# Linear attention: compact state, scores of the next tile issued ahead of the last values, carried part in two groups

## The chip, the cores and the metric

The kernel runs on one core of one Trainium2 chip. The metric is device time in microseconds (us) of one execution of the whole program. The program has four layers in a row (a mixed local and linear attention with a gate, a mixture of experts, a delta-rule attention and a channel mix). The change touches only the linear attention of the first layer, a stretch of some 330 us.

## The reference

The input is x of 2 batches x 1024 tokens x 128 features, 16 heads of 8 features. The part that matters is a causal linear attention in chunks, run five times on the same queries: once on keys and values themselves, and once for each of four levels on block means of them (blocks of 2, 4, 8 and 16 tokens) that went through a small matrix per level.

```python
qp, kp = phi(q), phi(k)                       # phi(x) = elu(x) + 1
def step(carry, inp):                         # one chunk of tokens
    s_kv, s_k = carry                         # 8 x 8 per head, 8 per head
    ...
    out = q_c @ s_kv + causal(q_c @ k_c.T) @ v_c
    norm = q_c . s_k + causal sums of q_c . k_c
    out = out / max(norm, 1e-6)
    return (s_kv + k_c.T @ v_c, s_k + sum(k_c)), out
glob = linear(q, k, v)
for lvl in range(4):
    glob = glob + softmax(haar_scale)[lvl] * linear(q, mean(k, 2**(lvl+1)) @ Wk[lvl].T, mean(v, ...) @ Wv[lvl].T)
```

A value of 1 is put beside the 8 features of every head (9 columns, `DE`), so that numerator and norm come out of the same matrix products.

## The kernel before

Everything is written out by hand: each engine has its own list of instructions in program order, and semaphores tie them together. The linear stage works through 16 tiles of 128 tokens (`NT`, two chunks of 64 tokens each, `c` = 0 and 1), and in a tile through 5 levels (`LV`, `l`). Two halves of heads (`hh`) per level give 10 steps `s` = 2l + hh per tile. All of it is fp32; TensorE runs an fp32 product as two records, so a matmul of the code is two rows of the trace ("x8" is 4 matmuls).

On TensorE (`linear_pe`) a tile has five kinds of work:

- **prep** (`prep_pe`, L459 to L468, pieces `i` = 0 to 6): projections and block means of the next tile's keys and values. ScalarE (`prep_act`) and VectorE (`prep_dve`, L527) turn them into `KF` (keys, both as they lie and turned) and `V9` (values with the column of ones).
- **scores** (L560, 4 matmuls of 64 x 64 weights and 512 columns): keys times queries of one level, into PSUM banks 0 and 1, one per `hh`. They wait until VectorE has read the last scores out of these banks (`d_A`).
- **mask** on VectorE (L640, 128 x 512): the causal mask times the scores of one step, into one of four buffers `AT`.
- **carried** part (L576, 4 matmuls with 72 columns, per level): queries times the state `SB` of the chunks before, into the output banks 2 (levels 0 to 2) and 3 (levels 3 and 4). It waits for `d_Sb`, and at the start of a tile for `d_quo`, the division of the tile before, which reads the same banks.
- **values** (L584, 8 matmuls with 18 columns per step): masked scores times `V9`, added into the output banks.
- **state** (L546, twice per tile, 5 matmuls with 128 x 128 weights and 144 columns): keys times values of one chunk, added up in PSUM banks 4 and 5. Of the 128 x 144 products of a level only the blocks on the diagonal (a head with itself) are wanted; VectorE (L630, two instructions) multiplies them with a head mask into `SB`.

After the last values of a tile VectorE divides (`finish`, L649 to L659, six instructions in four dependent steps), and later sums the levels (`collect`, L665).

The order around the boundary of two tiles, before: TensorE runs the last values of tile j, then state(j+1, 0), scores(j+1, level 0), prep pieces 0 and 1, scores(j+1, level 1), carried and values of level 0. VectorE runs mask 9 of tile j, `finish(j)`, the state of (j+1, 0), masks 0 and 1 of tile j+1, `collect(j)`, mask 2 and so on.

```python
            for j in range(NT):
                state(j, 0)
                scores(j, 0)
                for l in range(LV):
                    ...                        # prep pieces 2l, 2l + 1 of tile j + 1
                    if l + 1 < LV:
                        scores(j, l + 1)
                    values(j, 2 * l)           # begins with the carried part of level l
                    values(j, 2 * l + 1)
                    if l == 2:
                        state(j, 1)
```

## Time and profile before

| | |
|---|---|
| runs of the kernel before | 953.19 and 943.04 us, median 948.12 us |
| the profiled execution | 955.05 us, of which its span 953.2 us |
| TensorE | 70% busy with matmuls, mean granted clock 0.839 |
| VectorE | 68% busy |
| ScalarE, GpSimd | 40%, 30% busy |
| chain of work that ended last | TensorE 56%, VectorE 22%, issue 13%, GpSimd 4%, ScalarE 3% |

The stretch of the linear stage goes from about 172 us (first L546) to 504 us (last L584). The view by groups and the timeline give starts in microseconds from the span's start. Matmuls of one line that follow each other are merged into one row with their count; the length of such a row contains the tail of its last matmul, so that the cost of a piece is read from the start of its row to the start of the next. A bracket [0.43 <-DVE arena L640] says that the engine stood idle for 0.43 us before the row, and what ended it.

### The profile page before, as it was taken

The page shows a single profiled execution, that of the slowest core. Times are in us where ns is not written, and L with a number is a line of the kernel's source. Part 1 is how long each engine was busy: PE and PEld are TensorE (multiplying, and loading weights), DVE is VectorE, ACT ScalarE, POOL GpSimd, SP SyncE. Part 2 cuts the span into 40 slices and gives each one's busy share as a digit, 9 for nine tenths or more (in the row PEclk, how much of TensorE's full clock was granted, in tenths as well). Part 3 has the DMA queues.
Part 4 walks back from the last instruction along what each step waited for, and adds up shares of the span by engine and source line. Part 5 has one row for each costly group of instructions (what it writes and reads, how often), then busy time and mean ns, then how long its engine had stood idle before and what let it go on. Part 6 is the DMA issues. An engine that isn't in the chain of part 4 may idle for free.

```text
span 953.2 us, 21693 instructions
## 1 busy us (share of the span) xinstructions
PE 670.6 (70%) x9058; PEld 489.2 (51%) x9058; DVE 643.8 (68%) x1263; ACT 378.5 (40%) x905; POOL 287.3 (30%) x276
## 2 busy tenths in 40 slices
PE   3899999899999999999998789985500000000576
PEld 2688886676666766667766655564400000000564
DVE  6277774466655666655652764356999999899876
ACT  2566665432333332333303311225565454444034
POOL 6456664000000000000002000310478878787310
PEclk9999999999999999999979769998755555555587
DMA  4100000000000000000000004000000000000001
GB/s 181 21 8 10 14 14 13 1 1 2 11 4 2 2 12 3 2 1 2 2 1 2 1 1 90 1 1 1 2 0 0 1 0 0 1 0 0 1 1 44
DMA packets 8065, 10.97 MB, mean 12 GB/s; under 512 B 1296, under 2 KB 5648, under 8 KB 7840
## 3 DMA queue, kind: packets, MB, share of 16 engines
q1 hardware_dynamic: 7968, 9.60, 3.9%
q8 instruction: 71, 1.16, 0.5%
q14 instruction: 26, 0.21, 0.1%
HBM read 6.41 MB, written 1.08 MB: 8 GB/s over the span
## 4 chain that ended last, share of the span: by engine, by line
PE 56%; DVE 22%; issue 13%; POOL 4%; ACT 3%; DMA 0%; DVEq 0%; SPq 0%; POOLq 0%; ACTq 0%
PE PS L584 8%; PE PS L560 7%; PE PS L459 5%; PE PS L355 4%; PE PS L343 3%; PE PS L329 3%; PE PS L576 3%; PE PS L546 3%; PE PS L707 3%; DVE arena L640 2%; PE PS L466 2%; PE PS L720 2%; PE PS L293 2%; DVE arena L1257 2%; DVE arena L1265 1%
## 5 line engine op out<-in xcount | busy, mean ns | idle before, releaser
L640 DVE TENSOR_TENSOR arena<-PS,C 128x512 f32<-128x512 f32 x160 | 105.6, 686 | 100.7 <-PE PS L560 100.7
L924 PE MATMUL PS<-arena 64*64 64x8 f32 x112 | 8.4, 256 | 196.7 <-DVE arena L1309 192.7
L1041 ACT ACTIVATE arena<-arena 128x128 f32<-128x128 f32 x256 | 81.7, 390 | 94.7 <-DVE arena L1265 94.7
L924 PEld LDWEIGHTS PS<-arena 64*64 64x64 f32 x112 | 7.1, 212 | 199.4 <-DVE arena L1277 194.2
L1539 POOL TENSOR_TENSOR arena<-arena 128x512 f32<-128x512 f32 x4 | 5.0, 1271 | 340.9 <-PE PS L584 340.9
L560 PE MATMUL PS<-arena 64*64 64x512 f32 x640 | 89.8, 632 | 7.9 <-DVE arena L640 7.9
L584 PE MATMUL PS<-arena 128*64 128x18 f32 x2560 | 89.0, 212 | 0.0
L1127 POOL TENSOR_TENSOR arena<-arena 128x1024 f32<-128x1024 f32 x32 | 75.2, 2350 | 42.0 <-DVE arena L1265 42.0
L584 PEld LDWEIGHTS PS<-arena 128*64 128x64 f32 x2560 | 85.7, 141 | 0.5
L417 POOL TENSOR_TENSOR arena<-arena 128x512 f32<-128x512 f32 x64 | 66.6, 1041 | 52.9 <-DVE arena L400 48.0
L490 ACT ACTIVATE arena<-PS 128x512 f32<-128x512 f32 (+1 forms) x48 | 23.5, 524 | 137.7 <-PE PS L461 85.5
L391 DVE TENSOR_TENSOR arena<-PS,C 128x512 f32<-128x512 f32 x64 | 43.8, 686 | 23.9 <-PE PS L329 23.9
L576 PEld LDWEIGHTS PS<-arena 128*64 128x64 f32 x640 | 27.1, 138 | 53.5 <-issue 40.5
L1257 DVE TENSOR_REDUCE arena<-arena 128x64 f32<-128x576 f32 x64 | 48.2, 753 | 7.0 <-DVE arena L1253 0.5
L425 ACT ACTIVATE arena<-PS 128x512 f32<-128x512 f32 x64 | 38.2, 597 | 34.6 <-PE PS L343 32.8
L546 PE MATMUL PS<-arena 128*128 128x144 f32 x320 | 49.8, 305 | 1.9 <-ACT arena L515 1.9
L1265 DVE TENSOR_TENSOR arena<-arena,PS 128x512 f32<-128x512 f32 x64 | 44.1, 689 | 5.6
L1259 DVE TENSOR_TENSOR PS<-arena,PS 128x512 f32<-128x512 f32 x64 | 44.6, 696 | 2.2
L1253 DVE TENSOR_TENSOR arena<-arena,PS 128x512 f32<-128x512 f32 x64 | 43.9, 686 | 2.4
L546 PEld LDWEIGHTS PS<-arena 128*128 128x128 f32 x320 | 42.7, 196 | 3.0 <-issue 2.1
L400 DVE TENSOR_REDUCE arena<-arena 128x4 f32<-128x512 f32 x64 | 43.2, 676 | 0.0
L808 POOL TENSOR_TENSOR arena<-arena 128x512 f32<-128x512 f32 x8 | 10.1, 1267 | 109.4 <-ACT arena L858 109.4
(251 smaller groups left out, 1553.4 us busy)
## 6 DMA issues: line engine op xcount, KB each, us to landing
W<-wpack SPq DMA_DIRECT2D x1, 2532.5 KB, 10.4
arena<-arena SPq DMA_DIRECT2D x128, 16.0 KB
arena<-carry_in SPq DMA_DIRECT2D x4, 512.0 KB, 8.5
X<-x SPq DMA_DIRECT2D x4, 256.0 KB, 3.7
out<-X SPq DMA_DIRECT2D x4, 256.0 KB, 2.3
C<-cpack SPq DMA_DIRECT2D x1, 529.0 KB, 5.5
wk<-wkT SPq DMA_DIRECT2D x1, 64.0 KB, 10.3
wv<-wvT SPq DMA_DIRECT2D x1, 64.0 KB, 10.5
```

Source lines behind the costliest of these rows:

```text
L417: e.tensor_tensor(s, s, rowmax[:, u % 4, :].rearrange("p (h o) -> p h o", o=1).to_broadcast([P, 4, P]), ALU.subtract).then_inc(c_sub, 1)
L459: mm = lambda c, a, b: e.matmul(bank[:, c * P:(c + 1) * P], a, b, start=True, stop=True, skip_group_check=True)
L546: m = e.matmul(bank_of(STATE, l), KF[j % 2][:, 1, l, :], V9[j % 2][:, c, l, :], start=first, stop=True, skip_group_check=True)
L560: m = e.matmul(PS[CH * c:CH * c + CH, hh, :], KF[j % 2][r, 0, l, CH * c:CH * c + CH], qbd[(j // 4) % 2][r, 8 * hh:8 * hh + 8, t0:t0 + CH], ...
L576: e.matmul(bank_of(OUT, l, slice(CH * p, CH * p + CH))[:, c * HE // 2:(c + 1) * HE // 2], qf[:, t0:t0 + CH], SB[:, k % 4, l, :].rearrange( ...
L584: m = e.matmul(bank_of(OUT, l, r).rearrange("p (c a e) -> p c a e", c=2, e=DE)[:, :, hd // 2, :], AT[n % 4][:, h * CH:(h + 1) * CH], V9[j ...
L640: e.tensor_tensor(AT[n % 4].rearrange("p (h t) -> p h t", h=8), PS[:, n % 2, :].rearrange("p (h t) -> p h t", h=8), tri.to_broadcast([P, 8 ...
L1041: e.activation(Ra[:, cols], Rs[(t - 1) % 4][:, cols], ACT.Copy, scale=alp[:, t, h:h + 1]).then_inc(l_Ra, 1)
L1127: e.tensor_tensor(rq.rearrange("p (n c d) -> p n c d", c=2 * DH, d=DH), ring_[:, r0 * RC:(r0 + 2) * RC].rearrange("p (n c d) -> p n c d", ...
L1257: e.tensor_reduce(rx, rkb[par], AX, ALU.add).then_inc(l_x, 1)
L1259: e.tensor_tensor(state(ro), bc(rx.rearrange("p (h c o) -> p h c o", h=LH, o=1), [P, LH, 2 * DH, DH]), keys_at(2, t), ALU.mult).then_inc(l ...
L1265: e.tensor_tensor(Rs[t % 4], Ra, ro, ALU.add).then_inc(l_R, 1)
```

## The change

Four edits, all in the linear stage.

**Compact state.** The state's matmul is cut by groups `g` of 4 heads: 4 matmuls per level with 32 columns of weights and 36 columns of values, each into its own 32 partitions of PSUM, so 20 matmuls instead of 5, in bank 4 alone (5 x 36 = 180 columns). VectorE spreads the 180 columns over the 4 groups and multiplies with a mask `gmask` [128 x 144], prepared once, in one instruction of 720 columns in place of two of 432 and 288. `d_Sb` counts once per chunk.

**Carried part.** It is issued for all levels of an output bank at once: at step 0 with 3 x 72 columns, at step 6 with 2 x 72 columns; 8 matmuls per tile instead of 20.

**Next scores ahead.** scores(j+1, level 0) moves from behind state(j+1, 0) to the place between the values of steps 8 and 9 of tile j, with the waits for the next tile's keys and values (`d_phi`, `d_v9`) ahead of it.

**Masks ahead of the division.** VectorE does masks 0 and 1 of tile j+1 right behind mask 9 of tile j, and only then `finish(j)`, the state (j+1, 0), masks 2 and 3, `collect(j)`, mask 4 on. The semaphores of the division are joined into one (`d_div`), with the same order.

On TensorE, from the scores of level 4 of one tile to the scores of level 1 of the next (L560 scores, L576 carried, L584 values, L546 state, L461 and L459 prep), before:

```order
L560 MATMUL PS<-arena 64x512 x4
L576 MATMUL PS<-arena 64x72 x4
L584 MATMUL PS<-arena 64x2x9 x16
L576 MATMUL PS<-arena 64x72 x4
L584 MATMUL PS<-arena 64x2x9 x16
L546 MATMUL PS<-arena 128x144 x5
L560 MATMUL PS<-arena 64x512 x4
L461 MATMUL PS<-wk,hT 128x512
L459 MATMUL PS<-wk,hT 128x128
L459 MATMUL PS<-wv,hT 128x128
L560 MATMUL PS<-arena 64x512 x4
```

The same place now (L562 scores, L579 carried, L587 values, L547 state, L462 and L460 prep):

```order
L562 MATMUL PS<-arena 64x512 x4
L579 MATMUL PS<-arena 64x2x72 x4
L587 MATMUL PS<-arena 64x2x9 x24
L562 MATMUL PS<-arena 64x512 x4
L587 MATMUL PS<-arena 64x2x9 x8
L547 MATMUL PS<-arena 32x36 x20
L462 MATMUL PS<-wk,hT 128x512
L460 MATMUL PS<-wk,hT 128x128
L460 MATMUL PS<-wv,hT 128x128
L562 MATMUL PS<-arena 64x512 x4
```

The next tile's first scores stand ahead of the last 8 values and of the state, one carried part of two levels stands ahead of 24 values, and the state is 20 small matmuls.

On VectorE, from the last mask of a tile to `collect` (L640 mask, L649 to L659 division, L630 state, L665 collect), before:

```order
L640 TENSOR_TENSOR arena<-PS,C 128x512
L649 TENSOR_SCALAR arena<-PS 128x48
L649 TENSOR_SCALAR arena<-PS 128x32
L651 RECIPROCAL arena<-arena 128x80
L653 TENSOR_TENSOR arena<-arena,hsw 128x80
L659 TENSOR_TENSOR arena<-PS,arena 128x384
L659 TENSOR_TENSOR arena<-PS,arena 128x256
L630 TENSOR_TENSOR arena<-PS,C 128x432
L630 TENSOR_TENSOR arena<-PS,C 128x288
L640 TENSOR_TENSOR arena<-PS,C 128x512 x2
L665 TENSOR_REDUCE arena<-arena 128x128
```

The same place now (L643 mask, L652 to L662 division, L633 state, L668 collect):

```order
L643 TENSOR_TENSOR arena<-PS,C 128x512 x3
L652 TENSOR_SCALAR arena<-PS 128x48
L652 TENSOR_SCALAR arena<-PS 128x32
L654 RECIPROCAL arena<-arena 128x80
L656 TENSOR_TENSOR arena<-arena,hsw 128x80
L662 TENSOR_TENSOR arena<-PS,arena 128x384
L662 TENSOR_TENSOR arena<-PS,arena 128x256
L633 TENSOR_TENSOR arena<-PS,gmask 128x720
L643 TENSOR_TENSOR arena<-PS,C 128x512 x2
L668 TENSOR_REDUCE arena<-arena 128x128
```

Two masks moved from behind the division and the state to ahead of them, and the state is one instruction.

The core of the diff (the new semaphore names, and the division with its joined semaphore, are left out):

```diff
+        gmask = sb("gmask", [P, NH * DE])
...
@@ -527,7 +528,6 @@
             e.scalar_tensor_tensor(kf, ephi[:, i, 0:n].rearrange("p (l n) -> p l n", n=P), 1.0, kf,
                                    ALU.min, ALU.add).then_inc(d_phi, 1)
 
-        STATE = [(4, 0, 3), (5, 3, 5)]
         OUT = [(2, 0, 3), (3, 3, 5)]
         HE = NH * DE
 
@@ -540,11 +540,13 @@
             def state(j, c):
                 k = 2 * j + c
                 if k > 0:
-                    e.wait_ge(d_Sb, 2 * k)
+                    e.wait_ge(d_Sb, k)
+                first = j % (NT // NB) == 0 and c == 0
                 for l in range(LV):
-                    first = j % (NT // NB) == 0 and c == 0 and l in (0, 3)
-                    m = e.matmul(bank_of(STATE, l), KF[j % 2][:, 1, l, :], V9[j % 2][:, c, l, :],
-                                 start=first, stop=True, skip_group_check=True)
+                    for g in range(4):
+                        m = e.matmul(PS[32 * g:32 * g + 32, 4, 4 * DE * l:4 * DE * (l + 1)],
+                                     KF[j % 2][:, 1, l, 32 * g:32 * g + 32], V9[j % 2][:, c, l, 4 * DE * g:4 * DE * (g + 1)],
+                                     start=(first and l == 0), stop=True, skip_group_check=True)
                 m.then_inc(d_st, 1)
 
             def scores(j, l):
@@ -567,15 +569,16 @@
                 n = 10 * j + s
                 if s == 0 and j > 0:
                     e.wait_ge(d_quo, 2 * j)
-                if hh == 0:
+                if s in (0, 6):
+                    bk, a, b = OUT[s // 6]
                     for c in range(2):
                         k = 2 * j + c
-                        e.wait_ge(d_Sb, 2 * k)
+                        e.wait_ge(d_Sb, k)
                         t0 = j * P + CH * c
                         for p in range(2):
-                            e.matmul(bank_of(OUT, l, slice(CH * p, CH * p + CH))[:, c * HE // 2:(c + 1) * HE // 2],
+                            e.matmul(PS[CH * p:CH * p + CH, bk, 0:(b - a) * HE].rearrange("q (l c n) -> q l c n", c=2, n=HE // 2)[:, :, c, :],
                                      qf[:, t0:t0 + CH],
-                                     SB[:, k % 4, l, :].rearrange("q (a p e) -> q p a e", p=2, e=DE)[:, p, :, :],
+                                     SB[:, k % 4, a:b, :].rearrange("q l (a p e) -> q p (l a) e", p=2, e=DE)[:, p, :, :],
                                      start=(c == 0), stop=False, skip_group_check=True)
                 e.wait_ge(d_A, n + 1)
                 for h in range(8):
@@ -595,9 +598,9 @@
             e.wait_ge(v9_ones, 2)
             e.wait_ge(d_phi, 3)
             e.wait_ge(d_v9, 4)
+            scores(0, 0)
             for j in range(NT):
                 state(j, 0)
-                scores(j, 0)
                 for l in range(LV):
                     for i in range(2 * l, min(2 * l + 2, 7)):
                         if j + 1 < NT:
@@ -605,12 +608,13 @@
                     if l + 1 < LV:
                         scores(j, l + 1)
                     values(j, 2 * l)
+                    if l + 1 == LV and j + 1 < NT:
+                        e.wait_ge(d_phi, 3 * (j + 2))
+                        e.wait_ge(d_v9, 4 * (j + 2))
+                        scores(j + 1, 0)
                     values(j, 2 * l + 1)
                     if l == 2:
                         state(j, 1)
-                if j + 1 < NT:
-                    e.wait_ge(d_phi, 3 * (j + 2))
-                    e.wait_ge(d_v9, 4 * (j + 2))
 
         tri = cst("tri").rearrange("p (o t) -> p o t", o=1)
         smask = cst("hmask").rearrange("p (h o) -> p h o", o=1)
@@ -622,15 +626,14 @@
                 e.wait_ge(d_st, k + 1)
                 if k >= 4:
                     e.wait_ge(d_av, 5 * (k - 3) + 5)
-                for bk, a, b in STATE:
-                    o = SB[:, (k + 1) % 4, a:b, :]
-                    if c == 1 and (j + 1) % (NT // NB) == 0:
-                        e.memset(o, 0.0).then_inc(d_Sb, 1)
-                    else:
-                        e.tensor_tensor(o.rearrange("p l (h e) -> p l h e", e=DE),
-                                        PS[:, bk, 0:(b - a) * HE].rearrange("p (l h e) -> p l h e", l=b - a, e=DE),
-                                        smask.rearrange("p (l h) o -> p l h o", l=1).to_broadcast([P, b - a, NH, DE]),
-                                        ALU.mult).then_inc(d_Sb, 1)
+                o = SB[:, (k + 1) % 4, :, :]
+                if c == 1 and (j + 1) % (NT // NB) == 0:
+                    e.memset(o, 0.0).then_inc(d_Sb, 1)
+                else:
+                    e.tensor_tensor(o.rearrange("p l (g n) -> p l g n", g=4),
+                                    PS[:, 4, 0:LV * 4 * DE].rearrange("p (l g n) -> p l g n", l=LV, g=1).to_broadcast([P, LV, 4, 4 * DE]),
+                                    gmask.rearrange("p (l g n) -> p l g n", l=1, g=4).to_broadcast([P, LV, 4, 4 * DE]),
+                                    ALU.mult).then_inc(d_Sb, 1)
 
             def mask(j, s):
                 n = 10 * j + s
@@ -666,21 +669,28 @@
 
             e.wait_ge(zeroed, 4)
             e.wait_ge(v9_ones, 2)
+            e.tensor_copy(gmask.rearrange("p (h e) -> p h e", e=DE), smask.to_broadcast([P, NH, DE])).then_inc(d_mask, 1)
             for i in range(3):
                 prep_dve(e, 0, i)
+            e.wait_ge(d_mask, 1)
+            mask(0, 0)
+            mask(0, 1)
             for j in range(NT):
+                if j > 0:
+                    finish(j - 1)
                 state(j, 0)
-                mask(j, 0)
-                for s in range(10):
-                    if s + 1 < 10:
-                        mask(j, s + 1)
-                    if s == 0 and j > 0:
+                for s in range(2, 10):
+                    mask(j, s)
+                    if s == 3 and j > 0:
                         collect(j - 1)
-                    if s in (5, 6, 7) and j + 1 < NT:
-                        prep_dve(e, j + 1, s - 5)
-                    if s == 6:
+                    if s in (6, 7, 8) and j + 1 < NT:
+                        prep_dve(e, j + 1, s - 6)
+                    if s == 7:
                         state(j, 1)
-                finish(j)
+                if j + 1 < NT:
+                    mask(j + 1, 0)
+                    mask(j + 1, 1)
+            finish(NT - 1)
             collect(NT - 1)
 
 
```

## Rows read from the trace of the kernel before

**Rows 1.** Stretches: length, busy us (count) of PE, PEld, DVE, ACT, POOL, clock, DMA.

```profile
202.00:480.00 278.00, 272.43 (x4000) 192.79 (x4001) 174.96 (x323) 89.49 (x235) 0.00 (x0) 1.00 0.02 4
486.00:499.60 13.60, 13.60 (x150) 9.83 (x146) 4.29 (x7) 0.00 (x0) 0.00 (x0) 0.51 0.01 2
```

**Rows 2.** Groups by line, 202 to 480 us: count | busy, mean ns | idle, releaser.

```profile
L560 PE MATMUL PS<-arena 64*64 64x512 f32 x544 | 74.1, 615 | 5.6 <-DVE arena L640 5.6
```

**Rows 3.** Timeline of TensorE around a tile's end: start, length, line.

```profile
300.52 1.09 PE L560 MATMUL PS<-arena 64*64 64x512 f32 x8 [0.43 <-DVE arena L640]
...
310.88 1.49 PE L546 MATMUL PS<-arena 128*128 128x144 f32 x10
312.21 0.83 PE L459 MATMUL PS<-arena,C 128*128 128x128 f32 x6
312.97 1.09 PE L560 MATMUL PS<-arena 64*64 64x512 f32 x8
313.99 0.49 PE L576 MATMUL PS<-arena 128*64 128x72 f32 x8
314.31 1.06 PE L584 MATMUL PS<-arena 128*64 128x18 f32 x32
315.21 0.46 PE L576 MATMUL PS<-arena 128*64 128x72 f32 x8
...
316.61 1.49 PE L546 MATMUL PS<-arena 128*128 128x144 f32 x10
318.04 1.09 PE L560 MATMUL PS<-arena 64*64 64x512 f32 x8
319.06 1.12 PE L461 MATMUL PS<-wk,hT 128*128 128x512 f32 x2
...
321.05 1.09 PE L560 MATMUL PS<-arena 64*64 64x512 f32 x8 [0.43 <-DVE arena L640]
...
322.39 1.06 PE L584 MATMUL PS<-arena 128*64 128x18 f32 x32
323.38 1.12 PE L466 MATMUL PS<-wv,hT 128*128 128x512 f32 x2
```

**Rows 4.** Timeline of VectorE around the same place.

```profile
314.09 0.69 DVE L640 TENSOR_TENSOR arena<-PS,C 128x512 f32<-128x512 f32 x1 [0.71 <-PE PS L560]
...
315.30 0.68 DVE L640 TENSOR_TENSOR arena<-PS,C 128x512 f32<-128x512 f32 x1
316.73 0.30 DVE L649 TENSOR_SCALAR arena<-PS 128x48 f32<-128x48 f32 x2 [0.75 <-PE PS L584]
...
318.84 0.96 DVE L630 TENSOR_TENSOR arena<-PS,C 128x432 f32<-128x432 f32 x2
319.72 1.28 DVE L640 TENSOR_TENSOR arena<-PS,C 128x512 f32<-128x512 f32 x2
```

**Rows 5.** Timeline of TensorE elsewhere: matmuls with 64 columns of weights, 128 moving.

```profile
567.48 1.09 PE L727 MATMUL PS<-C,arena 128*64 128x128 f32 x16
568.50 1.12 PE L720 MATMUL PS<-hT,W 128*128 128x512 f32 x2
```

**Rows 6.** Stretch with L904 alone: 32 columns of weights, 96 moving; PE, PEld, clock, DMA.

```profile
653.90:658.00 4.10, 4.10 (x128) 3.91 (x128) 1.00 0.02 4
```

**Rows 7.** Groups by line and form: the state on VectorE, count | busy, mean ns.

```profile
L630 DVE TENSOR_TENSOR arena<-PS,C 128x432 f32<-128x432 f32 x11 | 6.6, 602 | 2.6 <-PE PS L546 2.6
L630 DVE TENSOR_TENSOR arena<-PS,C 128x288 f32<-128x288 f32 x11 | 4.9, 448 | 0.0
```

**Rows 8.** Timeline of TensorE in the last tile, which has no prep.

```profile
485.30 1.09 PE L560 MATMUL PS<-arena 64*64 64x512 f32 x8 [1.93 <-DVE arena L640]
...
486.85 1.84 PE L584 MATMUL PS<-arena 128*64 128x18 f32 x32
488.62 1.98 PE L560 MATMUL PS<-arena 64*64 64x512 f32 x8
...
497.06 2.77 PE L546 MATMUL PS<-arena 128*128 128x144 f32 x10
```

More of the change, by code:

```diff
@@ L213, in program @@
             sem("c_" + n) for n in ("S", "add", "max", "sub", "P", "T", "PT", "O", "rec", "loc"))
-        d_u, d_kvw, d_e, d_phi, d_v9 = (sem("d_" + n) for n in ("u", "kvw", "e", "phi", "v9"))
-        d_st, d_Sb, d_S, d_A, d_av, d_den, d_rden, d_rw, d_quo, d_glob = (
-            sem("d_" + n) for n in ("st", "Sb", "S", "A", "av", "den", "rden", "rw", "quo", "glob"))
+        d_u, d_kvw, d_e, d_phi, d_v9, d_mask = (sem("d_" + n) for n in ("u", "kvw", "e", "phi", "v9", "mask"))
+        d_st, d_Sb, d_S, d_A, d_av, d_div, d_quo, d_glob = (
+            sem("d_" + n) for n in ("st", "Sb", "S", "A", "av", "div", "quo", "glob"))
         e_diff, e_dT, e_dTs, e_g, e_gh, e_al, e_alpha, e_mix, e_mT, e_mTs, e_out = (
@@ L648, in finish @@
                     o = PS[:, bk, 0:(b - a) * HE].rearrange("p (l h e) -> p l h e", l=b - a, e=DE)
-                    e.tensor_scalar(den[:, 0, a:b, :], o[:, :, :, DH], EPS_LIN, None, ALU.max).then_inc(d_den, 1)
-                e.wait_ge(d_den, 2 * j + 2)
-                e.reciprocal(den[:, 1, :, :], den[:, 0, :, :]).then_inc(d_rden, 1)
-                e.wait_ge(d_rden, j + 1)
+                    e.tensor_scalar(den[:, 0, a:b, :], o[:, :, :, DH], EPS_LIN, None, ALU.max).then_inc(d_div, 1)
+                e.wait_ge(d_div, 4 * j + 2)
+                e.reciprocal(den[:, 1, :, :], den[:, 0, :, :]).then_inc(d_div, 1)
+                e.wait_ge(d_div, 4 * j + 3)
                 e.tensor_tensor(den[:, 2, :, :], den[:, 1, :, :],
                                 hsw[:, 0:LV].rearrange("p (l o) -> p l o", o=1).to_broadcast([P, LV, NH]),
-                                ALU.mult).then_inc(d_rw, 1)
-                e.wait_ge(d_rw, j + 1)
+                                ALU.mult).then_inc(d_div, 1)
+                e.wait_ge(d_div, 4 * j + 4)
                 for bk, a, b in OUT:
```

## The prediction, made before the changed kernel was run

> **What bounds the kernel now.** I read the stretches first, to see which engine the linear stage waits for. From 202 to 480 us TensorE is busy 272.4 of 278.0 us at the full clock, while VectorE is busy 175.0 and ScalarE 89.5 [rows 1]. So the stage is TensorE's own length plus the little that it waits. The groups by line say where it waits: the scores L560 stand idle for 5.6 us in this stretch, all of it for the masks L640 [rows 2]. Then the two timelines of one tile's end, side by side. The tiles are alike: one takes 321.05 - 300.52 = 20.53 us, from the scores of level 1 to the next ones [rows 3]. On TensorE [rows 3] the scores of level 1 start at 321.05 after 0.43 us of idleness; 13 tiles lie in the stretch, and 13 x 0.43 is the 5.6 us. On VectorE [rows 4] the reason is seen: the division starts at 316.73, when the last values are done, the state follows at 318.84, the first two masks only at 319.72, and the scores of level 1 need the banks that these masks free.
>
> The sum is made against the profiled execution, 955.05 us (span 953.2 and 1.85 around it). It is the longest of the three executions known (943.04, 953.19, 955.05, mean 950.4).
>
> **The boundary of two tiles.** Before, from the scores of level 4 (312.97) to those of level 1 of the next tile (321.05) it is 8.08 us [rows 3]. I build the same stretch again in the new order.
>
> - Scores of level 4: 313.99 - 312.97 = 1.02 us [rows 3].
> - The carried part of two levels, 4 matmuls with 144 columns. The trace has no such form. With 72 columns, 4 take 314.31 - 313.99 = 0.32 us [rows 3]; with the same 64 columns of weights and 128 moving, 8 take 568.50 - 567.48 = 1.02, so 4 take 0.51 [rows 5]. The line through both gives 0.57 us for 144 and 0.81 for 216. Bounds: no dearer than level by level (0.64 and 0.96), no cheaper than 0.51 for 144 and, with no cost at all for what is beyond 128 columns, 0.51 for 216.
> - 24 values: 16 take 0.99 (322.39 to 323.38) or 0.90 (314.31 to 315.21) [rows 3], so 1.35 to 1.49. That ends at 2.94 to 3.08 us.
> - The next scores must wait for mask 9, whose bank they take. It ends at 315.30 + 0.68 = 315.98, which is 3.01 after the scores of level 4 [rows 3, 4], and its predecessors on VectorE stand as before. With 0.06 for the semaphore the scores start at 3.07 and end at 4.09. So the wait for mask 9, which the last values have now, moves to the scores and costs nothing more.
> - 8 values, 0.50: 4.59.
> - The compact state, the term that is least known: 20 matmuls are 40 records instead of 10. The nearest row is L904, also with 32 columns of weights and 4 column groups, and more columns moving: 128 records in 4.10 us, 32 ns each [rows 6]. The values, with 64 columns of weights and only 18 moving, take 0.99/32 = 31 ns [rows 3]. That forms so different cost the same says that the record is the price, not the columns: 40 x 31 = 1.24 us. The state before takes 312.21 - 310.88 = 1.33 [rows 3]. Bounds: 1.33/4 = 0.33 if the four column groups ran fully side by side, 1.28 at L904's price, and 0.2 more at the worst for draining the array on either side. I take 1.24, next to the two rows, and 0.1 for the changes of tiling: the state followed by scores takes 318.04 - 316.61 = 1.43 against 1.33 [rows 3], so one such change is about 0.1. End: 5.93.
> - Prep 0 and 1: from 319.06 to where the idleness begins, 321.05 - 0.43 = 320.62, is 1.56 [rows 3]: 7.49.
>
> On entering the scores of level 1 nothing should wait: the masks 0 and 1 start 0.10 after the first scores (as mask 8 did, 314.09 after 313.99), at 4.19, and are through 1.28 later at 5.47 [rows 4]. The boundary takes 7.49 instead of 8.08, 0.59 less, in 14 tiles (the fifteenth, into the last tile, has no prep): **8.3 us**.
>
> The Trainium skill, "TensorEngine Tiling (Array Packing)", key properties, says that changing the tiling mode drains TensorE; my 0.1 is its size in the rows, and the new order has two more such changes per tile.
>
> **Is the division late instead?** It now stands behind the two masks, and behind it stands the state for VectorE's own queue; the carried part at step 0 waits for both. The division starts at 5.47 and lasts until the state starts, 318.84 - 316.73 = 2.11 [rows 4]: 7.58. The state as one instruction: 432 columns take 602 ns and 288 take 448 [rows 7], a line that gives 0.91 us for 720; bounds 0.6 (no dearer than 432) and 0.96 (the two of before in one row [rows 4]). It ends at 8.5. TensorE is through with the scores of level 1 at 7.49 + 1.02 = 8.51, then the first chunk's two carried matmuls run 0.4 us, and only the second chunk's need this state, at 8.9. The cover is 0.35 to 0.4 us; it is the least that I found. Behind it are masks 2 and 3 and the sum of levels, with prep 2 and 3 on TensorE meanwhile.
>
> **The rest of a tile.** Carried: level 0 costs 0.81 in place of 0.32, levels 1 and 2 are gone (0.64), so 0.15 less (levels 3 and 4 are in the boundary). The second state: 1.24 and 0.1 for one more change of tiling against 1.33, nothing. 16 x 0.15 = **2.4 us**.
>
> **The last tile** has no prep to hide masks, and the scores wait 1.93 us [rows 8]. Now the masks run during the last values and the state, but the division is in the open: TensorE, through with the state at 5.93 and with the scores of level 1 at 6.95, waits until 7.64 for the division and until 8.56 for the state. That is 1.2 us, and I count **0.4 us** of gain, as values come later. The mask `gmask` is made once, 144 columns, about 0.3 us (slope of [rows 7]) before VectorE's first key work, when it waits anyway: nothing; 0.3 if not hidden.
>
> Sum: 8.3 + 2.4 + 0.4 = 11.1 us. On the profiled execution's own time that is 944 us, on the median of the two runs 937, on the mean of the three 939.3. I give **939 us**.
>
> **Rivals.**
>
> 1. *The wait comes back one step on* (the change does not do what it says): the division and the state end later than TensorE needs them. For it: the cover of 0.35 us is shorter than any single term's doubt. Against it: this happens only if the prep, scores and values of the boundary are faster than in [rows 3], or the 720 columns dearer. It decides once the state ends 0.4 us later. If the 0.59 per boundary is lost, 2.8 remain: 947 us.
> 2. *The clock falls in each tile* (the slower side). Between prep 6 and the next prep 0 TensorE will have only scores, carried, values and the compact state, 5.9 us in one piece, where the full-array state cut that piece before. What speaks for it: in the last tile, without prep, the clock fell to half (1.2 GHz, 0.51 granted) after the wait, and stayed there from 486.0 to 499.6 while TensorE was busy all the time with just such work [rows 1]; it was back after the full-array state at 497.06 [rows 8]. Against it: there a 1.93 us wait came first, and here there is none. Price: 16 values and one set of scores at half clock cost 1.84 - 1.06 and 1.98 - 1.09 more [rows 3, 8], 1.7 us per tile, 15 tiles: 25 us, 964 us. It eats the gain from the seventh such tile on.
> 3. *The compact state is worth its small size.* If the four column groups ran side by side: at 0.33 us per state each second state of a tile saves 1.0 us (16 in all), and the first only the 0.35 us of cover above (5), before the division binds: 939 - 21 = 918 us. Against it: L904 has the same 32 columns of weights and still takes 32 ns per record [rows 6]. The Trainium skill, "TensorEngine Tiling (Array Packing)", theoretical speedup, gives up to 4x where the small dimension is 32; the row bears out no such factor.
> 4. *The last tile keeps its clock*, since its longest wait is 0.9 us instead of 1.93. At full clock three sets of values save 0.78 each, two of scores 0.89, the state 1.28 (2.77 against 1.49 [rows 3, 8]) and the carried parts some 0.8: about 6 us, 933 us.
>
> **How the numbers follow.** Chances: the forecast 0.55, rival 1 0.14, rival 2 0.08, rival 3 0.08, rival 4 0.15. The range leaves out the far ends of rivals 2 and 3: 924 to 952, and within it lie the doubts of the baseline (943 to 955 for one kernel), of the state (1.34 at worst, 3 us over 32 states) and of the carried part. A measurement of this kernel can tell about 2% from no change, which is 929 to 967 around the median. Faster than that: rival 3, a half of rival 4 and an edge of the forecast, 0.17. Slower: the upper end of rival 2, 0.03. Within: 0.80.
>
> **What would show it.** A tile of about 19.8 us, scores to scores, in place of 20.53. No idleness ahead of the scores of level 1, and mask 0 and 1 ahead of the division on VectorE. The state's row 1.2 to 1.35 us long from its start to the next; far less would speak for rival 3. Idleness ahead of the carried part would be rival 1, granted clock below 1.00 between 202 and 480 us rival 2, a granted clock near 1 in the last tile rival 4. The prediction is wrong if the compact state costs far from 31 ns per record, or if the carried part's 216 columns cost more than three times 72.

## The result, and the profile after

The changed kernel takes 920.26 us (median of 11 runs, 916.17 to 927.56), the kernel before 951.95 us (median of 10). The ratio is 0.9679, with a 95% interval of 0.9643 to 0.9715; between the medians it is 31.7 us less. The prediction, 939 us with a range of 924 to 952, expected a third of that. The profiled executions stand at 955.05 us before and 921.1 us after, 34 us apart.

The timeline of TensorE in the changed kernel, around a tile's end, which answers to [rows 3]:

```profile
299.65 0.57 PE L547 MATMUL PS<-arena 128*32 128x36 f32 x40
300.15 0.94 PE L460 MATMUL PS<-arena,C 128*128 128x128 f32 x6
301.01 1.09 PE L562 MATMUL PS<-arena 64*64 64x512 f32 x8
302.03 0.75 PE L579 MATMUL PS<-arena 128*64 128x144 f32 x8
302.61 1.53 PE L587 MATMUL PS<-arena 128*64 128x18 f32 x48
304.18 1.09 PE L562 MATMUL PS<-arena 64*64 64x512 f32 x8
305.20 0.65 PE L587 MATMUL PS<-arena 128*64 128x18 f32 x16
305.77 0.57 PE L547 MATMUL PS<-arena 128*32 128x36 f32 x40
306.27 1.12 PE L462 MATMUL PS<-wk,hT 128*128 128x512 f32 x2
...
307.77 1.09 PE L562 MATMUL PS<-arena 64*64 64x512 f32 x8
308.79 1.38 PE L579 MATMUL PS<-arena 128*64 128x216 f32 x8
310.00 1.06 PE L587 MATMUL PS<-arena 128*64 128x18 f32 x32
...
326.72 1.09 PE L562 MATMUL PS<-arena 64*64 64x512 f32 x8
```

From the scores of level 4 (301.01) to those of level 1 (307.77) it is now 6.76 us, against 8.08 before and 7.49 forecast. The idleness ahead of the scores of level 1 is gone. The state lasts 306.27 - 305.77 = 0.50 us, against 1.33 before and 1.34 forecast with its change of tiling: this is the miss. (The change of tiling falls on the prep behind it: the 6 records of L460 last 301.01 - 300.15 = 0.86 us, against 312.97 - 312.21 = 0.76 before [rows 3]. So a compact state saves about 0.73 us, not 0.83.) The carried part of two levels takes 302.61 - 302.03 = 0.58, forecast 0.57. But the one of three levels takes 310.00 - 308.79 = 1.21, forecast 0.81.

VectorE at the same place, which answers to [rows 4]:

```profile
305.29 1.29 DVE L643 TENSOR_TENSOR arena<-PS,C 128x512 f32<-128x512 f32 x2 [1.26 <-PE PS L562]
306.50 0.30 DVE L652 TENSOR_SCALAR arena<-PS 128x48 f32<-128x48 f32 x2
...
308.59 0.90 DVE L633 TENSOR_TENSOR arena<-PS,gmask 128x720 f32<-128x720 f32 x1
309.41 1.28 DVE L643 TENSOR_TENSOR arena<-PS,C 128x512 f32<-128x512 f32 x2
```

The two masks come first, 0.09 us after the scores that feed them end (305.20); the division follows, and the state ends at 308.59 + 0.90 = 309.49. One instruction of 720 columns takes 0.90 us, forecast 0.91. The second chunk's carried matmuls wait for it, which makes the row of L579 long (the first of the two further versions below takes them out of this wait).

The stretches of the changed kernel (columns as in [rows 1]) and its groups by line from 202 to 440 us:

```profile
202.00:440.00 238.00, 235.63 (x4184) 155.82 (x4187) 159.60 (x280) 82.38 (x217) 0.00 (x0) 1.00 0.02 5
451.90:470.50 18.60, 16.73 (x378) 10.80 (x378) 13.63 (x23) 1.48 (x4) 0.00 (x0) 1.00 0.01 3
```

```profile
L562 PE MATMUL PS<-arena 64*64 64x512 f32 x508 | 69.3, 614 | 0.7
```

The clock stays at 1.00 in the steady tiles, and in the last tile too (451.9 to 470.5), where it had been 0.51 before [rows 1]. The scores idle for 0.7 us in these 238 us, against 5.6 in 278 us before [rows 2].

Where the 34 us went, from starts in the two timelines (in brackets; the stage starts with L546 before and with L562 now, and ends where the row behind the last values starts):

| stretch | before | after | less |
|---|---|---|---|
| start of the stage to level 1 of tile 0 | 5.54 (171.81 to 177.35) | 4.42 (171.76 to 176.18) | 1.1 |
| 14 tiles, level 1 to level 1 | 14 x 20.53 (to 464.76) | 14 x 18.83 (to 439.85) | 23.7 |
| tile 14, level 1 to level 4 | 12.45 (to 477.21) | 12.06 (to 451.91) | 0.4 |
| tile 14, level 4, to the end of the stage | 26.15 (to 503.36) | 18.54 (to 470.45) | 7.6 |
| the rest of the program | | | 1.1 |

### The profile page after: what moved, and what is told of

Its sections match the earlier page's. It is cut to its first block, busy times and chain, and to the rows that moved or that the text cites. A ratio compares the mean times of both kernels' runs of the same rounds, so it can differ in the third digit from the quotient of the medians.

```text
span 919.2 us, 22815 instructions
## 1 busy us (share of the span) xinstructions
PE 640.4 (70%) x9634; PEld 454.8 (49%) x9634; DVE 637.9 (69%) x1232; ACT 379.6 (41%) x905; POOL 286.4 (31%) x276
## 4 chain that ended last, share of the span: by engine, by line
PE 56%; DVE 22%; issue 13%; POOL 5%; ACT 3%; DMA 1%; SPq 0%; DVEq 0%; POOLq 0%; ACTq 0%
PE PS L587 9%; PE PS L562 7%; PE PS L460 5%; PE PS L356 4%; PE PS L344 4%; PE PS L330 4%; PE PS L717 3%; PE PS L579 2%; PE PS L467 2%; PE PS L294 2%; PE PS L730 2%; DVE arena L1267 2%; DVE arena L1275 2%; DVE PS L1269 1%; POOL arena L1154 1%
## 5 line engine op out<-in xcount | busy, mean ns | idle before, releaser
L643 DVE TENSOR_TENSOR arena<-PS,C 128x512 f32<-128x512 f32 x160 | 105.6, 686 | 98.4 <-PE PS L562 98.4
L587 PEld LDWEIGHTS PS<-arena 128*64 128x64 f32 x2560 | 83.6, 138 | 40.0 <-issue 38.1
L562 PE MATMUL PS<-arena 64*64 64x512 f32 x640 | 88.0, 620 | 3.5 <-ACT arena L516 2.0
L587 PE MATMUL PS<-arena 128*64 128x18 f32 x2560 | 87.2, 211 | 0.0
L356 PE MATMUL PS<-arena 128*64 128x9 f32 x1024 | 42.2, 207 | 0.1
L430 ACT ACTIVATE arena<-arena 128x512 f32<-128x512 f32 x64 | 40.1, 626 | 5.2 <-POOL arena L418 5.0
L356 PEld LDWEIGHTS PS<-arena 128*64 128x64 f32 x1024 | 36.3, 137 | 10.9 <-issue 10.7
```

The lines of the kernel that those rows point to most:

```text
L356: m = e.matmul(PS[CH * (h % 2):CH * (h % 2) + CH, 6 + j % 2, o:o + DE], probT[u % 2][:, hh * P + CH * c:hh * P + CH * c + CH], v9l[:, 2 * ...
L562: m = e.matmul(PS[CH * c:CH * c + CH, hh, :], KF[j % 2][r, 0, l, CH * c:CH * c + CH], qbd[(j // 4) % 2][r, 8 * hh:8 * hh + 8, t0:t0 + CH], ...
L587: m = e.matmul(bank_of(OUT, l, r).rearrange("p (c a e) -> p c a e", c=2, e=DE)[:, :, hd // 2, :], AT[n % 4][:, h * CH:(h + 1) * CH], V9[j ...
L643: e.tensor_tensor(AT[n % 4].rearrange("p (h t) -> p h t", h=8), PS[:, n % 2, :].rearrange("p (h t) -> p h t", h=8), tri.to_broadcast([P, 8 ...
```

## Experiments

Two theories stood against each other. **Size**: the compact state costs what its small matmuls cost, and is most of the gain. **Order**: the state costs about what was forecast, and the moves of scores and masks, with the last tile's clock, are the gain.

### The compact state alone

The kernel before with the compact state of the diff above, its instruction on VectorE and its mask; nothing moved:

```diff
-                    m = e.matmul(bank_of(STATE, l), KF[j % 2][:, 1, l, :], V9[j % 2][:, c, l, :],
+                    for g in range(4):
+                        m = e.matmul(PS[32 * g:32 * g + 32, 4, 4 * DE * l:4 * DE * (l + 1)],
+                                     KF[j % 2][:, 1, l, 32 * g:32 * g + 32], V9[j % 2][:, c, l, 4 * DE * g:4 * DE * (g + 1)],
...
```

> The kernel before with the compact state alone (its matmuls, its one instruction on VectorE, the mask prepared once); order and carried part as before. Size theory: a compact state lasts 0.50 us instead of 1.33, as in the changed kernel. The second state of a tile saves 0.83 x 16 = 13 us; the first saves nothing, because the division, the state and two masks on VectorE (2.1 + 0.9 + 1.2 us behind the last values) end at the same time as before, and the wait ahead of the scores of level 1 grows from 0.43 to about 1.2 us: 952 - 13 to 15 = 937 to 939 us, ratio about 0.985. If the edits simply added up, 32 x 0.83 = 27 us would go: 925 us, ratio 0.972. Order theory (most of the gain comes from the new order): under 5 us.

Measured: 934.3 us, ratio 0.9805 (0.9781 to 0.9830), 18.6 us less. TensorE around a tile's end (scores L563, state L548):

```profile
303.67 1.09 PE L563 MATMUL PS<-arena 64*64 64x512 f32 x8
...
307.31 0.57 PE L548 MATMUL PS<-arena 128*32 128x36 f32 x40
307.82 1.09 PE L563 MATMUL PS<-arena 64*64 64x512 f32 x8
...
311.69 1.09 PE L563 MATMUL PS<-arena 64*64 64x512 f32 x8 [1.28 <-DVE arena L642]
...
323.41 1.09 PE L563 MATMUL PS<-arena 64*64 64x512 f32 x8
```

The state is 0.8 us shorter, and the wait behind it grows from 0.43 to 1.28: the boundary takes 311.69 - 303.67 = 8.02 us, as before (8.08). The first state's saving is lost to VectorE's chain of division, state and masks; the second's is kept (a tile takes 323.41 - 303.67 = 19.74 us). This is the size theory, down to the wait. The sum is some 4 us more than expected; in the profiled execution 2.5 of them are the start of the stage, 3.0 us to the scores of level 1 of tile 0 instead of 5.5, which this time ran at the full clock. The clock of that start differs between the profiled executions (full here and with the new order alone, half in the kernel before and the changed one), so the runs are better compared by their tiles; a table at the end of the experiments does it.

### The new order with the old state

The changed kernel with the state of before, on TensorE and on VectorE:

```diff
-                    for g in range(4):
...
+                    m = e.matmul(bank_of(STATE, l), KF[j % 2][:, 1, l, :], V9[j % 2][:, c, l, :],
+                                 start=first, stop=True, skip_group_check=True)
```

> The changed kernel with the state of before (5 matmuls of 128 x 144 in two banks, two instructions on VectorE); the new order and the grouped carried part stay. Size theory: the second state of a tile costs 0.83 us more, the first 0.83 less the wait of about 0.35 that the carried part now has for the state: 1.2 to 1.3 us per tile, 20 us, so about 940 us; 946 if the last tile also loses its clock. Order theory: within 5 us of the changed kernel, 920 to 925.

Measured: 936.92 us, ratio 0.9839 (0.9810 to 0.9868), 16 us less than before. TensorE (scores L561, state L547, carried L578):

```profile
308.28 1.09 PE L561 MATMUL PS<-arena 64*64 64x512 f32 x8
...
313.04 1.49 PE L547 MATMUL PS<-arena 128*128 128x144 f32 x10
314.37 1.02 PE L462 MATMUL PS<-wk,hT 128*128 128x512 f32 x2
...
315.77 1.09 PE L561 MATMUL PS<-arena 64*64 64x512 f32 x8
316.79 1.02 PE L578 MATMUL PS<-arena 128*64 128x216 f32 x8
317.63 1.06 PE L586 MATMUL PS<-arena 128*64 128x18 f32 x32
```

The boundary is 315.77 - 308.28 = 7.49 us, the forecast's figure, since a state of 1.33 is what the forecast had put there. The carried part of three levels takes 0.84: no wait, the cover of 0.35 us holds. So the sum of the order's part was forecast well, and with the compact state the wait appears because TensorE is 0.73 us earlier (6.76 against 7.49) at the same chain of VectorE. The time is 3 us under the expected 940. In the tiles the state is worth 19.95 - 18.83 = 1.12 us on average, not the expected 1.2 to 1.3, because the prep behind a compact state is 0.1 us longer.

### What a narrow matmul costs

Two of the seven rows in the changed kernel, one contiguous, one with a stride:

```diff
+            ww, ws = w("WqT"), W[:, 0:2048].rearrange("p (n c) -> p n c", c=64)
+            wm = w("WklT")
...
+            for r in range(20):
+                for g in range(4):
+                    e.matmul(PS[32 * g:32 * g + 32, 5, 0:36], ww[:, 32 * g:32 * g + 32], wm[:, 0:36], start=True, stop=True, skip_group_check=True)
...
+            for r in range(20):
+                for g in range(4):
+                    e.matmul(PS[32 * g:32 * g + 32, 5, 0:36], ws[:, :, 4 * (r % 4) + g], wm[:, 0:36], start=True, stop=True, skip_group_check=True)
...
```

> The changed kernel with seven rows of matmuls added behind the linear stage, 80 matmuls (160 records) each, on constants, results unused; only the rows' lengths are read. Weights of 32 columns, contiguous, with 36, 96 and 9 moving columns; weights of 32 columns a stride of 64 elements apart, with 36 and 96; weights of 64 columns with 36 and 18. Record theory (the prediction's: the record is the price): every row takes 160 x 31 ns = 5.0 us. Size theory: 36 columns take 2.0 us (12.5 ns per record as in the changed kernel), 96 columns 3.7 us, 64 columns of weights 4.6 to 5.0 us. If L904's 32 ns came from its strided weights, the strided rows take 5 us with 96 and with 36 columns; if from its 96 columns, the contiguous row of 96 takes 5 us.

The longest unbroken row of each form (weights by the second number: 32 or 64 columns; L1660, L1663 and L1672 contiguous, L1666 and L1669 with a stride):

```profile
469.59 1.56 PE L1660 MATMUL PS<-W 128*32 128x36 f32 x159
...
473.86 2.76 PE L1663 MATMUL PS<-W 128*32 128x96 f32 x124 [2.00 <-issue]
...
477.89 2.98 PE L1666 MATMUL PS<-W 128*32 128x36 f32 x128 [1.19 <-issue]
...
485.40 1.54 PE L1669 MATMUL PS<-W 128*32 128x96 f32 x54 [0.42 <-issue]
...
488.87 0.98 PE L1672 MATMUL PS<-W 128*32 128x9 f32 x95 [1.12 <-issue]
...
492.61 6.94 PE L1675 MATMUL PS<-W 128*64 128x36 f32 x126 [1.47 <-issue]
...
499.37 8.80 PE L1678 MATMUL PS<-W 128*64 128x18 f32 x159
```

Less the tail of one matmul (0.2 to 0.3 us), a record costs: 32 contiguous columns of weights with 36 moving 8.6 ns, with 9 moving 8.4, with 96 moving 20; strided weights with 36 moving 21 to 22, with 96 moving 23 to 25. The two rows with 64 columns of weights fell into half clock (granted 0.50 to 0.53) and cost 53 and 54 ns, whether 36 or 18 columns move; for the full clock the values' 31 ns stand [rows 3]. So there is no price per record of 31 ns. The values pay for 64 columns of weights, in two column groups. The delta rule's matmuls L904 [rows 6] have 96 moving columns and weights that lie 64 elements apart, as the code has them there (`tok[:, :, 4 * i + s]`); either alone brings a record to 20 ns or more here. But no row with 32 columns of weights comes to the 5 us (32 ns a record) that would explain L904 in full: that L904 takes 32 ns, and the strided row of 96 columns 23 to 25, stays open. The contiguous rows are cheaper than the size theory had them, too (12.5 and 23 ns). This is one execution.

The Trainium skill, "TensorE: Matmul & The Clock Gate", section "Wait — 56ns, not 53.3ns?", puts start-to-start of matmuls at no less than about 25 ns however small they are. The 8.6 ns differ, with four column groups in turn; the measurement decides.

### Two groups instead of four

In the changed kernel:

```diff
-                    for g in range(4):
+                    for g in range(2):
-                        m = e.matmul(PS[32 * g:32 * g + 32, 4, 4 * DE * l:4 * DE * (l + 1)],
+                        m = e.matmul(PS[64 * g:64 * g + 64, 4, 8 * DE * l:8 * DE * (l + 1)],
...
```

> The changed kernel with the state cut in 2 groups of 8 heads instead of 4 groups of 4: 10 matmuls (20 records) with 64 columns of weights and 72 moving columns, 360 columns of PSUM; VectorE's instruction still writes 720 columns. It has half the records of the compact state. By the record theory it is cheaper (20 x 31 = 0.62 us against a predicted 1.24, and by the measured 12.5 ns per record 0.25 against 0.50). By the size theory a record costs what its weights' columns and moving columns cost on one column group, shared by the groups that run side by side: the carried matmuls of 72 columns take 0.32 us for 8 records, so 20 take about 0.8 us, 0.3 more than the compact state. The second state of a tile then costs 16 x 0.3 = 5 us, the first lies in the wait of 0.36 us: about 925 us, ratio 0.972.

Measured: 922.64 us, ratio 0.9685 (0.9625 to 0.9744); the expected 0.972 lies within. The state's row, and the next one:

```profile
316.60 0.82 PE L547 MATMUL PS<-arena 128*64 128x72 f32 x20
317.36 0.94 PE L460 MATMUL PS<-arena,C 128*128 128x128 f32 x6
```

Half the records take 0.76 us instead of 0.50, so it is not their number that costs. The whole kernel is not distinguishable from the changed one, but a tile is longer, 19.01 us on average against 18.83; its row of three carried levels is 1.04 instead of 1.21 us, so part of the longer state only fills the wait.

### The clock of the last tile

In the kernel before:

```diff
+                    if j == NT - 1 and l == 0:
+                        keep_warm(e, 6, 16)
                     if l + 1 < LV:
                         scores(j, l + 1)
```

> The kernel before with 16 filler matmuls (bf16, 256 columns, 0.11 us each, results unused) in the last tile, ahead of the scores of level 1, where TensorE stood idle for 1.93 us; nothing else. It asks what the clock of the last tile is worth and what lost it. If the wait lost it: the granted clock stays near 1 in the last tile and some 6 us go, 947 us against 953, ratio 0.994. If the light work of that tile loses it by itself: the clock falls all the same and the time stays within 1 us.

Measured: 945.68 us, ratio 0.9940 (0.9909 to 0.9971), as expected. The filler, the scores behind it, and the stretch after:

```profile
479.63 1.92 PE L293 MATMUL PS<-nmaskb,identb 128*128 128x256 bf16 x16
481.62 1.09 PE L560 MATMUL PS<-arena 64*64 64x512 f32 x8
...
482.96 1.06 PE L584 MATMUL PS<-arena 128*64 128x18 f32 x32
```

```profile
484.00:498.00 14.00, 12.36 (x226) 9.11 (x226) 8.16 (x16) 0.00 (x0) 3.94 (x4) 1.00 0.01 2
```

With the idleness filled the clock stays at 1.00, and the values take 1.06 instead of 1.84 [rows 8]. From the last tile's first state to the end of the stage it is 16.64 us (477.19 to 493.83), against 22.50 before (480.86 to 503.36): 5.9 us. The filler is dense work itself, so this run alone does not clear the light work behind it. In the changed kernel there is no filler, and the last tile's waits are shorter and apart:

```profile
457.53 1.09 PE L562 MATMUL PS<-arena 64*64 64x512 f32 x8 [0.29 <-DVE arena L643]
459.63 0.62 PE L579 MATMUL PS<-arena 128*64 128x216 f32 x4 [1.01 <-DVE arena L662]
460.45 0.62 PE L579 MATMUL PS<-arena 128*64 128x216 f32 x4 [0.20 <-DVE arena L633]
```

Its light work runs at 1.00 all the same. The two runs with the new order and the old state wait 0.45 and 0.26 to 0.53, and keep the clock as well (1.00 over the last tile); the compact state alone, in the old order, waits 2.79 us there and falls to half clock. So in this tile the long wait lost the clock, and the light work alone does not. How long a wait it takes the runs do not tell: at the start of the stage TensorE waits 1.91 us in the kernel before and in the one with the compact state alone, and behind it the granted clock was 0.61 in the former and 1.00 in the latter; in the price run it stayed at 1.00 behind 2.00 us.

### The grouped carried part alone

In the kernel before, with the matmuls of the diff above:

```diff
-                if hh == 0:
+                if s in (0, 6):
+                    bk, a, b = OUT[s // 6]
...
```

> The kernel before with the grouped carried part alone. By the prediction's sum 0.81 in place of 0.32 and 0.64 gone, 0.15 us per tile; what levels 3 and 4 save is hidden behind mask 9. 16 tiles: 2.4 us, ratio 0.9975. If the grouped form costs the same per column as the single one (no saving): ratio 1.000.

Measured: 952.29 us, ratio 1.0019 (0.9987 to 1.0051): no saving, 0.9975 is outside. TensorE (carried L577, values L585):

```profile
304.06 1.09 PE L560 MATMUL PS<-arena 64*64 64x512 f32 x8
305.08 1.11 PE L585 MATMUL PS<-arena 128*64 128x18 f32 x32
306.12 0.49 PE L459 MATMUL PS<-C,arena 128*128 128x128 f32 x2
...
320.92 1.02 PE L577 MATMUL PS<-arena 128*64 128x216 f32 x8
321.77 1.06 PE L585 MATMUL PS<-arena 128*64 128x18 f32 x32
```

The three levels cost 0.85 us instead of 3 x 0.32, but 16 values that follow the scores directly take 306.12 - 305.08 = 1.04 instead of 0.99, at two levels. 0.85 - 0.96 + 0.10 is nothing. The carried row had been standing where the engine changes its tiling anyway. A tile takes 20.53 us on average, as before.

### The new order alone

In the kernel before, both moves of the diff above (TensorE's is shown; VectorE's, with the joined semaphores, is as there):

```diff
                     values(j, 2 * l)
+                    if l + 1 == LV and j + 1 < NT:
+                        e.wait_ge(d_phi, 3 * (j + 2))
+                        e.wait_ge(d_v9, 4 * (j + 2))
+                        scores(j + 1, 0)
                     values(j, 2 * l + 1)
...
```

> The kernel before with the new order alone (next scores ahead of the last values, masks 0 and 1 ahead of the division); state and carried part as before. The run with the full state in the new order and the grouped carried part took 937 us; without the grouping 2 to 4 us more, 939 to 941 us, ratio 0.987, of which about 6 us because the last tile keeps its clock (granted clock near 1 there). If the clock was kept by the grouped carried part, the last tile is at half clock and the time is 945 us.

Measured: 939.94 us, ratio 0.9895 (0.9828 to 0.9962). That is the expected figure, in part by luck: it was built on a grouping worth 2 to 4 us, and a tile takes 19.95 us on average here and 19.95 in the run with grouping. Behind the new order, too, the grouping is worth nothing that the tiles show, and the intervals of the two runs overlap. The last tile keeps its clock without compact state or grouping, so the order keeps it.

### What still waits: two further versions

The wait of the three carried levels for the state concerns only the second chunk's matmuls. They can follow 8 values:

```diff
-                if s in (0, 6):
+                if s in (0, 1, 6):
                     bk, a, b = OUT[s // 6]
-                    for c in range(2):
+                    for c in ((0,), (1,), (0, 1))[(0, 1, 6).index(s)]:
```

> The changed kernel with one more move: at the start of a tile the carried matmuls of the second chunk, which alone need the newest state, are issued behind the 8 values of step 0 instead of ahead of them. If the carried part waits for the state of VectorE (its row is 1.21 us long to the next start in the steady tiles, 0.85 in the first tile, which has no division ahead), 0.36 us per tile go, 15 tiles: 5 us, about 915 us, ratio 0.963 to before. Rival: the wait only moves to the next masks or to the division, and the time stays at 920.

Measured: 916.59 us, ratio 0.9620 (0.9598 to 0.9642). TensorE:

```profile
304.74 1.09 PE L562 MATMUL PS<-arena 64*64 64x512 f32 x8
305.76 0.62 PE L579 MATMUL PS<-arena 128*64 128x216 f32 x4
306.21 0.59 PE L587 MATMUL PS<-arena 128*64 128x18 f32 x16
306.64 0.59 PE L579 MATMUL PS<-arena 128*64 128x216 f32 x4
307.07 0.59 PE L587 MATMUL PS<-arena 128*64 128x18 f32 x16
...
323.32 1.09 PE L562 MATMUL PS<-arena 64*64 64x512 f32 x8
```

The carried rows take 0.45 and 0.43 us now, without a wait. This tile takes 323.32 - 304.74 = 18.58 us, 0.37 less than the same tile of the changed kernel, 18.95 (307.77 to 326.72): the wait was real, and it went. The other version moves a piece of VectorE's key work as well:

```diff
                 for s in range(2, 10):
+                    if s == 8 and j + 1 < NT:
+                        prep_dve(e, j + 1, 2)
                     mask(j, s)
...
-                    if s in (6, 7, 8) and j + 1 < NT:
+                    if s in (6, 7) and j + 1 < NT:
```

> The run with the deferred carried matmuls of the second chunk (916.6 us), and on VectorE the third piece of the next tile's keys moved from behind mask 8 to ahead of it, where VectorE stood idle for 0.45 us. Mask 9 ends about 0.35 us earlier, and the next scores, which wait about 0.12 us for it, start when the 24 values ahead are through: 15 x 0.12 = 1.8 us, 914.8 us. If that wait is not there, 916.6.

Measured: 909.4 us, ratio 0.9578 (0.9521 to 0.9635), the fastest of all. The 24 values ahead of the next scores:

```profile
314.74 1.53 PE L587 MATMUL PS<-arena 128*64 128x18 f32 x48
316.20 1.09 PE L562 MATMUL PS<-arena 64*64 64x512 f32 x8
```

They now take 1.46 us to the next start, against 1.57 in the changed kernel. The step was expected to give 1.8 us, and the tiles show it: 18.38 us on average against 18.50, 1.7 us in 14 tiles. The medians are 7 apart; the rest does not lie in the tiles, and the intervals of the two versions overlap.

One tile in every run (mean of the 14 from the scores of level 1 of tile 0 to those of tile 14):

| kernel | us per tile | less than before |
|---|---|---|
| before | 20.53 | |
| grouped carried part alone | 20.53 | 0.00 |
| compact state alone | 19.74 | 0.79 |
| new order alone | 19.95 | 0.58 |
| new order and grouping, old state | 19.95 | 0.58 |
| changed kernel, state in two groups | 19.01 | 1.52 |
| changed kernel | 18.83 | 1.70 |
| with the second chunk's carried part deferred | 18.50 | 2.03 |
| and the piece of key work moved | 18.38 | 2.15 |

The compact state and the order are worth 0.79 and 0.58 us alone and 1.70 together: the first state of a tile, whose saving VectorE's chain swallows in the old order, is worth 0.33 us once the order has moved that chain.

## Why the prediction was wrong

- **The compact state** is the step that failed: "That forms so different cost the same says that the record is the price, not the columns: 40 x 31 = 1.24 us." The two rows agreed by chance. One paid for 64 columns of weights, the other for more moving columns and, at least in part, for weights with a stride. A contiguous record of the compact form costs 8.6 ns; 40 of them are 0.34 us. The row takes 0.50 us and makes the prep behind it 0.1 longer; that what lies above 0.34 is the change of tiling is likely, but no run isolates it. The bounds, 0.33 to 1.28, held it; the choice between them was wrong, and the range stopped short of the low end. For the second state alone 16 x 0.73 is 12 us. Rival 3 had this mechanism, at a chance of 0.08: the second state in full, and of the first only what the cover leaves. That its 918 us lie so near the measured 920 is partly luck: it counts the state at 0.33 us and the carried part's 2.4 us, which did not come, and leaves out the last tile's clock, 6 us that did. The rule of the Trainium skill, "TensorEngine Tiling (Array Packing)", section "Theoretical Speedup", up to 4x for 32 columns, set aside on L904's row, was nearer: 1.33 to 0.50 is 2.7x, or 2.2x with the 0.1 us in the prep.
- **The last tile's clock** was rival 4, at 0.15 and 6 us, left out of the sum. It came, and the filler run prices it at 5.7 us (0.9940; 5.9 in its trace). The forecast had its waits right (1.2 us in the open, measured 1.5 in three pieces) and still put the half clock into its sum.
- **The division as the next wait** was rival 1, and it came in part. The cover was read rightly, 0.35 to 0.4 us: with the old state no wait, with the compact one 0.37 us per tile. But rival 1 looked for faster prep, scores and values, or dearer 720 columns, and these kept to the forecast (7.49 us in sum with the old state, 0.90 against 0.91); the faster state used the cover up, as rival 3 had said. This is why the first state of a tile gives 0.73 in the boundary and gives 0.37 back behind it.
- **The boundary** was right but for the state: 7.49 us forecast and measured with the old state, and mask 9 ahead of the next scores as described. That it agrees to the hundredth is luck: the prep starts 314.37 - 308.28 = 6.09 us in, forecast 5.93, and lasts 1.40, forecast 1.56, since behind the old state it needs no change of tiling.
- **The carried part** missed: 2.4 us forecast, nothing measured, alone or behind the new order. The columns' price was right (0.57 and 0.81 against 0.58 and 0.84); what was missing is that the values behind pay the change of tiling instead.
- **The clock in each tile** (rival 2) did not fall: 1.00 from 202 to 440 us.

From the sum's 11.1 us: 12 more for the second states (16 x 0.73), 5 for the first ones less their wait (15 x 0.36), 6 for the clock, 2 less for the carried part make 32. The profiled executions lie 34 us apart; 1.1 of that is the start of the stage and 1.1 the rest of the program, which the sum does not hold.

## What to carry to other kernels

Take the price of an unseen form from a row that agrees with it in every operand (columns of weights, their stride, moving columns); that two unlike rows cost the same is no reason that their common part is the cause. A saving in front of another engine's chain is worth nothing until that chain is moved, and then the chain is the next wait: the first state of a tile saves 0.73 us on TensorE, was worth next to nothing in the old order (a boundary of 8.02 us against 8.08) and 0.33 us in the new one. An idle stretch can cost more than its length: the last tile's wait of 1.93 us, ahead of light matmuls, cost a further 5.7 us through the clock, though a wait of that length did not cost it everywhere.

## What was not expected of the hardware

- Four column groups in turn, with contiguous weights of 32 columns, take one fp32 record each 8.6 ns; the same with weights 64 elements apart 21 to 22 ns.
- In such a dense row TensorE stood idle for 0.42 to 2.00 us without a wait that the profile shows ("issue", in the price rows). That the matmuls were done faster than new ones came would explain it, but is not shown. In the stage itself, at 40 records in a row, this is not seen.
